# New orders of work for all engines, of the loads and of the PSUM banks

**Profile.** One profiled execution on the slowest core, in us unless ns is written; L12 is line 12 of the kernel. 1 busy time (PEld: TensorE's weight loads), 2 busy tenths in 40 slices (PEclk: granted clock), 3 DMA queues, 4 the chain that ended last, 5 costly groups with the idle time before them and its releaser, 6 DMA issues.

```text
span 127.2 us, 3470 instructions; the slowest of 8 cores (126.3 to 127.6 us)
## 1 busy us (share of the span) xinstructions
PE 115.3 (91%) x1200; PEld 95.0 (75%) x1200; DVE 99.4 (78%) x321; ACT 58.8 (46%) x160; POOL 37.5 (30%) x75
## 2 busy tenths in 40 slices
PE   6679999999999989999999988799986998969891
PEld 6668999998888767777786966597775987657660
DVE  0336988679989996989895998797997979894671
ACT  4011182375430045111836736565485699539900
POOL 0226988400270206000809502606080002000230
PEclk9999988888899999999999999999999999999999
DMA  4899999999710000000000000000000000000022
GB/s 92 182 286 305 321 305 316 355 356 332 294 57 0 0 3 5 0 5 0 0 5 0 0 5 0 0 8 0 0 0 5 0 8 3 0 5 0 0 82 82
DMA packets 3184, 10.87 MB, mean 85 GB/s; under 512 B 352, under 2 KB 1120, under 8 KB 2912
## 3 DMA queue, kind: packets, MB, share of 16 engines
q1 hardware_dynamic: 3168, 10.67, 27.0%
HBM read 10.14 MB, written 0.52 MB: 84 GB/s over the span
## 4 chain that ended last, share of the span: by engine, by line
PE 62%; DVE 19%; issue 8%; DMA 6%; SPq 1%; DVEq 1%; POOL 1%; ACT 0%; ACTq 0%
PE bank L955 40%; PE bank L988 7%; DVE held L765 6%; DMA held<-data 6%; PE bank L1016 5%; PE bank L998 4%; PE bank L960 3%; DVE c_smx L772 2%; SPq L320 1%; PE bank L1005 1%; DVE c_zy L808 1%; DVE c_yt L821 1%; DVE c_stats L652 1%; DVE c_ty L793 1%; PE bank L1129 1%
## 5 line engine op out<-in xcount | busy, mean ns | idle before, releaser
L453 ACT ACTIVATE held<-bank 128x512 f32<-128x512 f32 x32 | 16.7, 609 | 9.1 <-PE bank L1005 9.1
L765 DVE SCALAR_TENSOR_TENSOR held<-bank,b_wt,held 128x256 f32<-128x256 f32 x32 | 15.3, 481 | 1.5 <-PE bank L955 0.3
L955 PE MATMUL bank<-held 128*128 128x128 f32 (+1 forms) x80 | 13.7, 319 | 1.9 <-DMA held<-data 1.8
L955 PEld LDWEIGHTS bank<-held 128*128 128x128 f32 x80 | 11.5, 205 | 2.9 <-DMA held<-data 2.5
L955 PE MATMUL bank<-we_h,b_th 128*128 128x512 f32 x32 | 11.6, 445 | 0.0
L955 PE MATMUL bank<-we_h,b_tl 128*128 128x512 f32 x32 | 10.2, 400 | 0.0
L955 PE MATMUL bank<-we_l,b_th 128*128 128x512 f32 x32 | 10.2, 399 | 0.0
L772 DVE TENSOR_REDUCE c_smx<-bank 128x4 f32<-128x512 f32 x16 | 10.0, 679 | 0.1
L772 DVE TENSOR_REDUCE e_smx<-bank 128x4 f32<-128x512 f32 x16 | 10.0, 677 | 0.1
L947 DVE SCALAR_TENSOR_TENSOR d_wx<-held,d_e 128x512 f32 x12 | 8.6, 739 | 1.8 <-issue 0.9
L955 PE MATMUL bank<-d_t,d_wx 128*128 128x128 f32 x64 | 8.9, 284 | 0.1
(11 more groups left out here) (168 smaller groups left out, 272.2 us busy)
## 6 DMA issues: line engine op xcount, KB each, us to landing
held<-data SPq DMA_DIRECT2D x1, 3072.0 KB, 25.5
held<-data SPq DMA_DIRECT2D x4, 512.0 KB, 11.0
held<-data SPq DMA_DIRECT2D x5, 256.0 KB, 8.7
held<-data SPq DMA_DIRECT2D x3, 384.0 KB, 8.1
held<-data SPq DMA_DIRECT2D x1, 1024.0 KB, 14.9
held<-data SPq DMA_DIRECT2D x1, 640.0 KB, 26.5
out<-e_out SPq DMA_DIRECT2D x4, 128.0 KB, 1.8
held<-data SPq DMA_DIRECT2D x1, 320.0 KB, 6.4
```

Of the source, the lines that this page charges most:

```text
L453: nc.scalar.activation(pt[s][g][:, :, :], tiles(psum(f"{s}_u{g}", t)), ACT.Exp).then_inc(sem[f"{s}_u.free"], 1)
L765: nc.vector.scalar_tensor_tensor(stream[t], psum(s[:4], t)[:, i * D:(i + 1) * D], b_wt[now][:, e:e + 1], stream[t], ALU.mult, ALU.add).the ...
L955: return nc.tensor.matmul(dst, lhs, rhs, start=k == 0, stop=k == last)
```

**Old kernel.**

| | before |
|---|---|
| time, median of 3 runs (lowest to highest) | 129.52 us (129.45 to 130.02) |
| profiled execution: its time | 129.38 us |
| its span, slowest core (all cores) | 127.6 us (126.3 to 127.6) |
| PE busy, one core's page of 127.2 us | 115.3 us (91%) |
| DVE busy | 99.4 us (78%) |
| ACT busy | 58.8 us (46%) |
| POOL busy | 37.5 us (30%) |
| chain that ended last, by engine | PE 62%, DVE 19%, issue 8%, DMA 6% |
| DMA rate of the third to sixth 1/40 of the span | 286, 305, 321, 305 GB/s |

**Reference program.**

```python
# step a: retention without softmax; the weight falls with distance
x = x + tanh(g_xattn[0]) * ((xpos(ln(x) @ Wq.T) @ xpos(ctx @ Wk.T).T * decay) @ (ctx @ Wv.T))
# step b: the top 2 of 8 experts for each token
gate = softmax(ln(x) @ Wg + bg); top-2, made to sum to 1
x = x + tanh(g_ffn[0]) * sum_e gate[:, e] * (ln(x) @ We[e].T + be[e])
# step c: 16-head softmax attention; keys from ctx, queries from x, values are ctx
x = x + tanh(g_xattn[1]) * ((softmax(q @ k.T / 4) @ ctx) @ Wc.T + bc)
# step d: for each batch, the mean token picks the top 2 of 4 experts, which are mixed into Wq, Wk, Wv
logits = relu(mean(ln(x)) @ Wg1 + bg1) @ Wg2 + bg2; weights = softmax(top 2)
W = sum_e weights[e] * W[e]     # for q, k and v
# step e: 16-head softmax attention with these, then Wo
x = x + tanh(g_ffn[1]) * (softmax(q @ k.T / 4) @ v @ Wo + bo)
```

**Patch.** SCHEDULE and BANK are replaced; no function changes, and every core does the same products, reductions, exponentials and loads. What changes:

- TensorE: other orders throughout. Four `idle` steps stay at the start, two move into the later part.
- Loads: x2 and q go ahead of the tables `turn`, k1 and we3 ahead of we1, c1 and rows ahead of we2 and q1, and mix is last.
- Between VectorE and GpSimd: a_nm.0, a_nm.2, a_qa.0, b_lo.3, we_lo3 and d_nm.0 go to GpSimd; a_ka.0, a_nm.3, c_nm.1 to c_nm.3, e_z2.0 and e_z2.2 go to VectorE, e_z2.1 to GpSimd.
- Banks: newly given to all products.

The lists of TensorE, GpSimd and the loads are whole; those of ScalarE, VectorE and the banks are cut.

```diff
 SCHEDULE = {
     "pe": """
-        idle.0 idle.1 idle.2 idle.3 idle.4 idle.5 a_k.0 a_tr.0 a_k.1 a_k.2 a_tr.1 a_q.0 a_q.1 a_k.3 a_r.0 a_v.0 a_v.1 a_r.1 a_tr.2
-        a_tr.3 a_o.0 a_o.1 a_q.2 a_v.2 a_v.3 a_q.3 c_k.0 b_tr.0 b_tr.1 c_k.1 b_g.0 b_g.1 c_k.2 a_r.2 a_r.3 b_m1.0 a_o.2 a_o.3 b_w.0
-        b_w.1 b_m0.0 b_be.0 b_be.1 b_m2.0 b_m3.0 b_tr.2 b_tr.3 b_m0.1 b_g.2 b_g.3 b_m2.1 b_m1.1 b_m1.2 b_m3.1 c_tr.0 b_w.2 b_m0.2
-        c_q.0 b_w.3 b_be.2 b_m2.2 c_s.0 c_tr.1 b_be.3 b_m1.3 c_q.1 b_m3.2 c_s.1 c_mt.0 b_m0.3 c_ua.0 c_ub.0 b_m2.3 c_mt.1 b_m3.3
-        c_tr.2 c_v.0 c_q.2 c_ua.1 c_ub.1 c_o.0 c_s.2 c_tr.3 c_k.3 c_q.3 c_v.1 d_tr.0 c_mt.2 c_s.3 c_ua.2 c_ub.2 d_h.0 c_o.1 d_lg.0
-        c_v.2 c_mt.3 c_ua.3 c_ub.3 d_tr.1 c_o.2 d_h.1 d_q.0 c_v.3 d_lg.1 d_k.0 d_v.0 c_o.3 d_tr.2 e_s.0 d_h.2 d_k.1 d_lg.2 d_q.1
-        d_v.1 d_tr.3 e_s.1 e_mt.0 e_ua.0 e_ub.0 d_h.3 d_k.2 d_q.2 d_lg.3 e_v.0 e_mt.1 e_ua.1 e_ub.1 d_q.3 e_s.2 d_k.3 d_v.2 e_v.1
-        e_s.3 e_mt.2 e_ua.2 e_ub.2 e_ua.3 e_mt.3 d_v.3 e_ub.3 e_v.2 e_o.0 e_o.1 e_v.3 e_o.2 e_b.3 e_o.3
+        idle.0 idle.1 idle.2 idle.3 a_k.0 a_k.1 a_tr.0 a_k.2 a_tr.1 a_q.0 a_q.1 a_v.0 a_v.1 a_tr.2 a_k.3 a_q.2 a_r.0 a_r.1 a_tr.3
+        a_o.0 a_o.1 c_k.0 c_k.1 a_q.3 b_tr.0 b_tr.1 a_v.2 b_g.0 b_g.1 a_v.3 a_r.2 a_r.3 b_m0.0 a_o.2 b_m1.0 b_w.0 b_w.1 a_o.3 b_be.0
+        b_be.1 b_m2.0 b_m3.0 b_tr.2 b_tr.3 b_m0.1 b_g.2 b_m2.1 b_g.3 b_m1.1 b_m3.1 b_m1.2 c_tr.0 b_w.2 c_k.2 c_q.0 b_be.2 b_m0.2
+        b_m2.2 c_tr.1 c_s.0 c_q.1 b_m3.2 b_w.3 c_s.1 b_m1.3 b_be.3 c_mt.0 b_m0.3 c_ua.0 c_ub.0 b_m2.3 b_m3.3 c_v.0 c_tr.2 c_ua.1
+        c_mt.1 c_q.2 c_ub.1 c_o.0 c_s.2 c_tr.3 c_k.3 c_q.3 c_v.1 c_mt.2 d_tr.0 c_s.3 c_ua.2 c_ub.2 d_h.0 c_o.1 d_lg.0 c_v.2 c_mt.3
+        c_ua.3 c_ub.3 idle.4 d_tr.1 c_o.2 d_h.1 c_v.3 d_lg.1 d_k.0 d_q.0 d_v.0 c_o.3 d_tr.2 d_k.1 e_s.0 d_h.2 d_q.1 d_lg.2 d_v.1
+        d_tr.3 e_s.1 e_mt.0 d_h.3 e_ua.0 e_ub.0 d_k.2 d_q.2 d_lg.3 e_ua.1 e_mt.1 e_v.0 e_ub.1 d_q.3 d_k.3 e_s.2 e_v.1 d_v.2 e_s.3
+        idle.5 e_mt.2 e_ua.2 e_ub.2 e_ua.3 e_mt.3 d_v.3 e_v.2 e_ub.3 e_o.0 e_o.1 e_v.3 e_b.3 e_o.2 e_o.3
     """,
     "act": """
-        a_tr.0 a_tr.1 a_v.0 we_hi0.0 a_v.1 a_tr.2 gates.0 we_hi1.0 a_tr.3 a_v.2 a_v.3 b_tr.0 b_tr.1 b_hi.0 we_hi2.0 c_k.0 b_e.0
...
-        e_p0.2 e_p1.2 e_p2.2 e_mt.3 e_p3.2 e_yb.0 e_yb.1 d_v.3 e_p0.3 e_p1.3 e_p2.3 e_p3.3 e_yb.2
+        a_tr.0 a_tr.1 a_tr.2 a_v.0 a_v.1 we_hi0.0 a_tr.3 gates.0 c_k.0 b_tr.0 b_tr.1 c_k.1 a_v.2 b_hi.0 b_e.0 we_hi1.0 b_e.1 a_v.3
...
+        e_p0.2 e_p1.2 e_p2.2 e_p3.2 e_mt.3 e_yb.0 e_yb.1 d_v.3 e_p0.3 e_p1.3 e_p2.3 e_p3.3 e_yb.2
     """,
     "dve": """
-        warm.0 a_st.0 a_ag.0 a_nm.0 a_st.1 a_ag.1 a_k.0 a_st.2 a_nm.1 a_ag.2 a_k.1 a_st.3 a_q.0 a_ag.3 a_qa.0 a_q.1 a_nm.2 a_qa.1
...
-        d_c0.3 d_w0.3 e_z0.0 d_w1.3 d_c2.2 d_c1.3 d_w2.3 d_b0.3 d_b1.3 e_z1.0 e_m0.2 e_m1.2 e_m2.2 e_m3.2 e_z0.1 e_mh.2 e_ml.2
-        e_m0.3 e_m1.3 e_m2.3 e_m3.3 d_c2.3 e_mh.3 e_ml.3 e_z1.1 e_z3.0 e_z2.1 e_z3.1 e_z0.2 e_z1.2 e_z3.2 e_o.0 e_o.1 e_z0.3 e_z1.3
-        e_z2.3 e_z3.3 e_o.2 e_o.3
+        warm.0 a_st.0 a_ag.0 a_st.1 a_ag.1 a_st.2 a_ag.2 a_nm.1 a_k.0 a_ka.0 a_q.0 a_k.1 a_st.3 a_ag.3 a_q.1 a_qa.1 a_k.2 a_nm.3
...
+        e_z0.0 d_w0.3 d_w1.3 e_z1.0 d_b0.3 d_w2.3 d_b1.3 e_z2.0 d_c2.2 e_m0.2 e_m1.2 e_m2.2 e_m3.2 e_z0.1 e_mh.2 e_m0.3 e_ml.2
+        e_m1.3 e_m2.3 e_m3.3 d_c2.3 e_z1.1 e_mh.3 e_ml.3 e_z3.0 e_z3.1 e_z0.2 e_z1.2 e_z2.2 e_o.0 e_o.1 e_z3.2 e_z0.3 e_z1.3 e_z2.3
+        e_z3.3 e_o.2 e_o.3
     """,
     "pool": """
-        a_ve.0 a_rs.0 a_ve.1 a_rs.1 a_ka.0 a_ka.1 fill.0 a_ve.2 a_ve.3 a_rs.2 a_rs.3 a_nm.3 we_lo0.0 a_ka.3 b_ve.0 b_ve.1 b_rs.0
-        b_rs.1 a_qa.3 b_ve.2 b_ve.3 b_rs.2 b_rs.3 select.0 c_ve.0 c_rs.0 c_ve.1 c_rs.1 c_nm.1 c_ve.2 c_rs.2 c_nm.2 c_xb.0 c_ve.3
-        c_rs.3 c_nm.3 c_xb.1 d_xb.0 d_ve.0 d_rs.0 c_xb.2 c_xb.3 d_ve.1 d_rs.1 d_nm.1 d_ve.2 d_rs.2 d_nm.2 d_ve.3 d_rs.3 d_nm.3
-        d_xb.1 e_z2.0 e_z2.2 d_xb.2 d_xb.3
+        a_ve.0 a_rs.0 a_nm.0 a_ve.1 a_rs.1 a_ve.2 a_rs.2 a_nm.2 a_qa.0 a_ka.1 a_ve.3 a_rs.3 fill.0 we_lo0.0 b_ve.0 b_ve.1 b_rs.0
+        b_rs.1 a_qa.3 a_ka.3 select.0 we_lo3.0 b_ve.2 b_ve.3 b_rs.2 b_rs.3 c_ve.0 c_rs.0 b_lo.3 c_ve.1 c_rs.1 c_ve.2 c_xb.0 c_xb.1
+        c_rs.2 c_ve.3 c_rs.3 c_xb.2 d_ve.0 d_rs.0 d_nm.0 c_xb.3 d_ve.1 d_rs.1 d_nm.1 d_ve.2 d_rs.2 d_nm.2 d_ve.3 d_rs.3 d_nm.3
+        e_z2.1 d_xb.0 d_xb.1 d_xb.2 d_xb.3
     """,
     "sp": """
-        in_x0.0 in_ctx0.0 in_x1.0 in_turn.0 in_x2.0 in_q.0 in_x3.0 in_v.0 in_we0.0 in_we1.0 in_q1.0 in_we2.0 in_k1.0 in_vp.0
-        in_we3.0 in_rows.0 in_mix.0 in_c1.0 e_out.0 e_out.1 e_out.2 e_out.3
+        in_x0.0 in_ctx0.0 in_x1.0 in_x2.0 in_q.0 in_turn.0 in_v.0 in_x3.0 in_we0.0 in_k1.0 in_we3.0 in_we1.0 in_vp.0 in_c1.0
+        in_rows.0 in_we2.0 in_q1.0 in_mix.0 e_out.0 e_out.1 e_out.2 e_out.3
     """,
 }
...
 BANK = {
-    "idle": "7 7 7 7 7 7", "a_k": "0 2 3 7", "a_tr": "1 4 5 6", "a_q": "5 6 1 5", "a_r": "1 4 5 0", "a_v": "0 2 4 2",
-    "a_o": "0 3 1 4", "c_k": "7 6 2 6", "b_tr": "0 3 6 1", "b_g": "1 4 0 6", "b_m1": "3 3 5 5", "b_w": "7 5 4 1", "b_m0": "0 7 7 6",
...
-    "e_u": "6245 3570 3705 4612", "e_v": "2 0 0 7", "e_o": "3 5 4 0",
+    "idle": "7 7 7 7 3 5", "a_k": "0 1 3 0", "a_tr": "2 4 4 4", "a_q": "5 6 5 6", "a_v": "7 2 7 4", "a_r": "1 6 5 0",
+    "a_o": "7 2 2 5", "c_k": "3 1 0 2", "b_tr": "4 5 3 5", "b_g": "2 3 6 3", "b_m0": "6 0 1 6", "b_m1": "1 5 7 0", "b_w": "7 3 6 7",
...
+    "e_u": "4561 2536 6350 7241", "e_v": "4 3 5 3", "e_o": "0 6 7 5",
 }
```

More of the change, by code:

```diff
@@ L78 @@
[L78 to L81, removed]
@@ L82 @@
-        e_p0.2 e_p1.2 e_p2.2 e_mt.3 e_p3.2 e_yb.0 e_yb.1 d_v.3 e_p0.3 e_p1.3 e_p2.3 e_p3.3 e_yb.2
+        a_tr.0 a_tr.1 a_tr.2 a_v.0 a_v.1 we_hi0.0 a_tr.3 gates.0 c_k.0 b_tr.0 b_tr.1 c_k.1 a_v.2 b_hi.0 b_e.0 we_hi1.0 b_e.1 a_v.3
+        b_hi.1 we_hi2.0 we_hi3.0 b_w.0 b_w.1 b_tr.2 b_tr.3 b_hi.2 b_e.2 c_tr.0 b_hi.3 b_w.2 c_q.0 b_e.3 c_k.2 c_tr.1 c_q.1 b_w.3
+        c_mt.0 c_p0.0 c_p1.0 c_p2.0 c_p3.0 c_tr.2 c_mt.1 c_q.2 c_p0.1 c_p1.1 c_p2.1 c_p3.1 c_tr.3 c_k.3 c_q.3 c_mt.2 d_tr.0 c_p0.2
+        c_p1.2 c_p2.2 c_p3.2 d_e.0 c_mt.3 c_p0.3 c_p1.3 d_tr.1 c_p2.3 c_p3.3 d_e.1 d_k.0 d_q.0 d_tr.2 d_k.1 d_q.1 d_v.0 d_tr.3 d_e.2
@@ L83 @@
+        d_v.1 e_mt.0 e_p0.0 e_p1.0 e_p2.0 e_p3.0 d_q.2 d_e.3 e_mt.1 d_k.2 e_p0.1 e_p1.1 e_p2.1 e_p3.1 d_q.3 d_k.3 d_v.2 e_mt.2
+        e_p0.2 e_p1.2 e_p2.2 e_p3.2 e_mt.3 e_yb.0 e_yb.1 d_v.3 e_p0.3 e_p1.3 e_p2.3 e_p3.3 e_yb.2
     """,
     "dve": """
-        warm.0 a_st.0 a_ag.0 a_nm.0 a_st.1 a_ag.1 a_k.0 a_st.2 a_nm.1 a_ag.2 a_k.1 a_st.3 a_q.0 a_ag.3 a_qa.0 a_q.1 a_nm.2 a_qa.1
-        a_k.2 a_ka.2 a_r.0 a_r.1 a_k.3 a_o.0 a_o.1 b_st.0 b_st.1 a_q.2 b_ag.0 b_ag.1 we_lo1.0 b_nm.0 a_qa.2 b_nm.1 a_q.3 b_lo.0
@@ L87 @@
[L87 to L98, removed]
@@ L99 @@
-        d_c0.3 d_w0.3 e_z0.0 d_w1.3 d_c2.2 d_c1.3 d_w2.3 d_b0.3 d_b1.3 e_z1.0 e_m0.2 e_m1.2 e_m2.2 e_m3.2 e_z0.1 e_mh.2 e_ml.2
-        e_m0.3 e_m1.3 e_m2.3 e_m3.3 d_c2.3 e_mh.3 e_ml.3 e_z1.1 e_z3.0 e_z2.1 e_z3.1 e_z0.2 e_z1.2 e_z3.2 e_o.0 e_o.1 e_z0.3 e_z1.3
-        e_z2.3 e_z3.3 e_o.2 e_o.3
+        warm.0 a_st.0 a_ag.0 a_st.1 a_ag.1 a_st.2 a_ag.2 a_nm.1 a_k.0 a_ka.0 a_q.0 a_k.1 a_st.3 a_ag.3 a_q.1 a_qa.1 a_k.2 a_nm.3
+        a_r.0 a_r.1 a_q.2 a_o.0 a_o.1 b_st.0 b_st.1 b_ag.0 b_ag.1 a_qa.2 b_nm.0 b_nm.1 a_ka.2 a_k.3 a_q.3 b_g0.0 b_g1.0 b_lo.0
@@ new lines @@
+        b_g0.1 b_g1.1 b_g2.0 b_g3.0 b_g2.1 b_g4.0 b_w0.0 b_g3.1 a_r.2 a_r.3 setup.0 we_lo1.0 b_g4.1 b_w1.0 b_w0.1 b_w1.1 b_w2.0
+        b_w2.1 b_lo.1 we_lo2.0 a_o.2 a_o.3 b_st.2 b_st.3 b_ag.2 b_be.0 b_ag.3 b_m0a.0 b_m0b.0 b_nm.2 b_nm.3 b_m1a.0 b_m1b.0 b_m2a.0
+        b_m2b.0 b_m3a.0 b_m3b.0 b_lo.2 c_st.0 b_be.1 b_m0a.1 b_g0.2 c_ag.0 b_g1.2 b_g2.2 b_m0b.1 b_m1a.1 b_g0.3 b_g3.2 b_g4.2 b_w0.2
+        b_w1.2 b_w2.2 c_nm.0 b_m1b.1 b_m2a.1 b_m2b.1 b_m3a.1 b_m3b.1 b_g1.3 setup_rows.0 c_st.1 b_be.2 c_ag.1 b_g2.3 b_g3.3 b_g4.3
@@ new lines @@
+        c_nm.1 b_m0a.2 b_m0b.2 b_w0.3 b_w1.3 b_m1a.2 b_m1b.2 b_w2.3 c_m0.0 c_m1.0 c_m2.0 c_m3.0 b_m2a.2 b_m2b.2 b_m3a.2 b_m3b.2
+        c_mh.0 c_ml.0 c_m0.1 c_m1.1 c_m2.1 c_m3.1 b_be.3 c_st.2 c_ag.2 c_mh.1 b_m0a.3 b_m0b.3 b_m1a.3 b_m1b.3 b_m2a.3 b_m2b.3 c_nm.2
+        b_m3a.3 b_m3b.3 c_ml.1 c_z0.0 c_z1.0 c_st.3 c_z2.0 c_z3.0 c_ag.3 c_nm.3 c_o.0 d_st.0 d_ag.0 c_m0.2 c_m1.2 c_m2.2 c_m3.2
+        c_mh.2 c_ml.2 c_z0.1 c_z1.1 c_z2.1 c_z3.1 c_m0.3 c_m1.3 c_m2.3 d_h.0 c_m3.3 d_hb.0 c_mh.3 c_o.1 c_ml.3 d_g0.0 d_g1.0 d_st.1
@@ new lines @@
+        d_g2.0 d_ag.1 d_i.0 c_z0.2 d_w0.0 c_z1.2 d_w1.0 c_z2.2 d_b0.0 c_z3.2 d_c1.0 d_c0.0 d_c2.0 d_h.1 c_o.2 d_hb.1 d_st.2 d_w2.0
+        d_ag.2 c_z0.3 d_g0.1 d_b1.0 c_z1.3 d_g1.1 c_z2.3 d_g2.1 c_z3.3 d_w0.1 d_i.1 d_c1.1 d_w1.1 d_c2.1 d_b0.1 c_o.3 d_w2.1 d_st.3
+        d_c0.1 d_ag.3 d_b1.1 e_m0.0 d_h.2 d_hb.2 e_m1.0 e_m2.0 d_g0.2 e_m3.0 d_g1.2 e_mh.0 d_g2.2 e_ml.0 d_i.2 e_m0.1 d_w0.2 d_h.3
+        e_m1.1 d_c1.2 d_c0.2 e_m2.1 e_m3.1 d_hb.3 e_mh.1 d_w1.2 d_w2.2 d_b0.2 d_g0.3 d_b1.2 e_ml.1 d_g1.3 d_g2.3 d_i.3 d_c0.3 d_c1.3
```

**Predicted.** TensorE was taken to bound the kernel, so only its waits could be won: start 0.5, middle 0.4 net, tail 0.3, about 1.2 us in sum, taking 129.5 to 128.3 us, range 126.6 to 130.2 us.

**Effect.** New time over old: 0.994, so faster.

| | before | after |
|---|---|---|
| time, median of 20 runs each, measured together | 129.72 us | 129.25 us |
| ratio, 95% interval | | 0.994 (0.9913 to 0.9968) |
| span of the profiled execution, slowest core (all cores) | 127.6 us (126.3 to 127.6) | 126.1 us (124.2 to 126.1) |

The change makes the kernel 0.6% faster, about 0.8 us (0.4 to 1.1 by the interval).

A forecast was written before the change was run, and what follows sets the result against it.

The forecast's parts named there:

- TensorE bounds the kernel and only its waits can be won: Whole kernel: TensorE never rests from 12 to 44 us, its matmuls stay the same, so only its waits can be won.
- The start wins 0.5 us: At the start: tables "turn" load behind x2 and q, ending TensorE's load waits about 0.6 us earlier; 0.5 us counted.
- both waits for loads: At the start: TensorE waits 1.18 us and 0.43 us for loads; both were to end about 0.6 us earlier.
- The middle wins 0.4 us net: From 80 us on: TensorE idles 3.7 us in three windows; the new order wins part of it, 0.4 us net.
- The fear that the moved idle steps cost 0.76 us each: From 80 us on: each idle step moved there costs 0.76 us unless it falls into a wait.
- The tail wins 0.3 us: In the tail: batch 2's division is shorter on VectorE than GpSimd, first two outputs come earlier; 0.3 us counted.
- The way to a slower time: Late windows: VectorE reaches maxima later, moved idle steps (1.5 us) displace work; about 130.4 us; slower by over 0.5%: 0.18.

**Why the prediction was partly right and partly wrong.**

**What decided the time.** The main cause of the gain is one wait of TensorE in attention e, batch 2, that went: it is worth 0.74 us of the 0.9 us by which the last 45 us of the kernel got shorter. In the kernel before, the turned maxima went into bank 5 and the repeated scores right behind them wanted banks 3, 7, 0 and 5, so they stood until ScalarE had copied the maxima out. In the new kernel the maxima have a bank that these scores do not use. Timeline of TensorE and ScalarE, before (core 3) and after (core 4), with the turning of the maxima (L1129), ScalarE's copy (L469) and the repeated scores (L998):

```profile
110.92 0.30 PE L1129 MATMUL bank<-held,e_mxw 128*128 128x128 f32 x1
111.25 0.63 ACT L469 ACTIVATE e_mxt<-bank,held 128x128 fp32r<-128x128 f32 x2 [1.45 <-PE bank L1129]
112.24 1.12 PE L998 MATMUL bank<-e_qt,e_km 32*128 32x128 f32 x29 [1.02 <-DVE e_smx L772]
```

```profile
110.97 0.30 PE L1129 MATMUL bank<-held,e_mxw 128*128 128x128 f32 x1 [0.34 <-DVE e_mxw L786]
111.20 1.17 PE L998 MATMUL bank<-e_qt,e_km 32*128 32x128 f32 x32
111.31 0.63 ACT L469 ACTIVATE e_mxt<-bank,held 128x128 fp32r<-128x128 f32 x2 [1.89 <-PE bank L1129]
```

The scores follow the maxima after 0.23 us instead of 1.32 us. The row of before names VectorE's maxima as releaser, but by the lists of banks these scores need none of the maxima that VectorE was then taking; it was ScalarE's copy, ended at 111.88 us. With only that bank shared again in the new kernel, the last 45 us grew by 0.74 us and the kernel took 1.001 (0.997 to 1.006) of before. The bank needs the new orders too: with the repeated scores' bank exchanged for one of batch 3's scores in the old kernel, the end stayed where it was (1.003, 0.998 to 1.009). Nine banks are wanted at that point (four for the scores of batch 3 that are not yet read, one for the turned maxima, four for the repeated scores) and eight are there, so one is always shared, and the new order shares one that VectorE has read in time, because it takes the first maximum of batch 3 earlier; that part is read from the lists and the trace, and no run has that move alone. The gain belongs to the part behind 80 us as a whole: the new second part behind the old first one took 0.986 (0.974 to 0.998) of the kernel before, and the old second part behind the new first one kept its 45.0 us. The Trainium skill, "PSUM — Partial Sum Buffer", under its heading on bank collisions, has PSUM guarded by bank and quadrant, with the whole bank as the simple version. This kernel takes the simple version, and no run here shows a collision; but the trace agrees with what follows from it, that a group of four banks waits for the slowest reader of any of them.

**TensorE bounds the kernel and only its waits can be won: right.** From the first repeated scores of attention c (c_ua.0, at about 59 us) to the end of the last residual the gain is 1.2 us on the mean of the cores: 0.2 us up to the fourth (c_ua.3, at about 80 us), 1.0 us behind it (0.9 us on seven cores, 1.4 us on core 3). The work of TensorE between these marks is the same but for two idle steps more, so it is waits that went.

**The start wins 0.5 us: this step failed.** It said that both waits for loads would end 0.6 us earlier, and that taking two idle steps away "alone brings nothing", because x1 holds TensorE there. Neither came out. The first product with wq0, which follows these waits, started at 10.44 to 11.41 us before and at 10.00 to 12.01 us after, on the mean of the eight cores at 10.97 and 11.24 us. On core 3 it came earlier (10.90 instead of 11.41 us), on five others later.

What the missing idle steps brought is a slower clock. TensorE stood for 1.7 to 2.0 us in one piece on five of eight cores, and on three of these the granted clock was 0.50 or 0.51 between 8 and 10 us, the 1.2 GHz level. On one of them wq0's product started at 12.01 instead of 10.95 us. The Trainium skill, "TensorE: Matmul & The Clock Gate", Part 1, says that the clock drops to half after an idle stretch and comes back after a busy one; the trace agrees in direction, though waits of 1.71 and 1.72 us left the clock at 1.00 and one of 1.74 us did not. Over all traces 11 of 32 cores fell with four idle steps at the start and none of 32 with six.

Since the time is that of the slowest core, it is the cores that fall that count: the slowest reached c_ua.0 at 59.16 instead of 59.27 us, so 0.1 us is left of the 0.5 us. In other executions, without the 0.81 stretch of these two, the new start had nothing to show at c_ua.0 even where the clock held: 57.7 us on the mean of 10 cores, and 57.6 us on 6 cores with the two idle steps put back, against 57.6 us on 16 cores with the old start. The cores that fell came at 58.7 us. Over all 16 cores with four idle steps that is 0.4 us later than the old start (an estimate from these means), which would bring the 1.2 us behind c_ua.0 down to the 0.8 us measured. Where the lead of earlier loads is lost before c_ua.0 stays open, and what the start costs in the median time is not shown.

**The middle wins 0.4 us net: the size was off.** It asked how much of 3.7 us of waits would go, and took the chain from maxima to the second scores as fixed. That chain was held by a bank: c_ua.3 to the repeated scores of attention e, batch 2 (e_ua.2) got 1.0 us shorter (32.5 to 31.45 us), and with that one bank shared again it was 32.3 us. The fear that the moved idle steps cost 0.76 us each was unfounded: without them the last part took 44.03 us as with them (44.05 us).

**The tail wins 0.3 us, since the division of batch 2 leaves GpSimd: failed as put, small otherwise.** From e_ua.2 to the end the new kernel takes 12.6 us, the old one 12.5 us. So nothing that the division on VectorE may have won shows in the end. What the earlier first outputs did win is the store: on core 3 of before the last residual waited for one that took 4.0 us to land, and ended 0.5 us late; with the old tail that was seen on 4 of 20 cores at full clock (three of them with two banks exchanged in the old kernel), with the new one on none of 34, though there too a store took up to 3.9 us to land.

**The way to a slower time did not occur:** VectorE is busy 9.40 of 10 us between 90 and 100 us and takes three more normalisations, but the maxima of batch 2 were turned at the same distance behind c_ua.3 as before (31.2 us in both).

The sum was 1.2 us against a measured 0.8 us (0.4 to 1.1): the middle gave more than was counted (0.9 us against 0.4), the start and the tail less. That the forecast came near is in part luck, as errors of opposite sign met in the sum, and the bank that decided the time is not in it.

**What to carry to other kernels.**

When an instruction group claims several PSUM banks at once, list who used each bank last: a small product placed directly ahead of it, in one of its banks, turns an independent group into one that waits for that product's reader. Products of zeros ahead of the first load are worth their place until the data is there; shortening them is free only if the wait that they leave does not let the clock fall. And a mean over cores hides what the slowest one does, so read the start on every core: in 19 executions of the new kernel the slowest core's span lay 1.2 us above the mean of the eight, in 15 later ones of the old kernel 0.8 us.

**What the runs showed of the hardware.**

- The granted clock fell to about 0.5 (1.2 GHz) behind waits of TensorE that summed to 1.6 to 2.6 us between 4.4 and 8.4 us, on 11 of 32 cores of kernels with four idle steps. The length of the longest wait does not decide it: one core fell behind waits of 1.06 and 0.55 us, and others kept 1.00 behind a single wait of 1.79 or 2.13 us. Behind six idle steps waits of 1.17 and 0.68 us, or of 1.51 us, left it at 1.00, as on all 32 cores with six.
- The stretch at 0.81 of the kernel before (15 to 23 us long, begun at 15 to 19 us) was there after the change as well (11 to 15 us long), and the clock was back at 1.00 behind it although TensorE did not rest (on core 0 of before it is busy for 15.00 of the 15 us at 0.81 and for 11.00 of the next 11 us at 1.00). It was absent on the cores at full clock of all six experiments, so the starts of marks can be compared only within one of these two groups.
- The second of the four 128 KB stores took 3.0 to 4.0 us to land on 26 of 64 cores, where the others mostly took 1.7 to 2.1 us.
- Distances between marks behind c_ua.3 repeat within 0.1 us from core to core at one clock, save where a residual waits for a store, so the traces resolve 0.1 us where the times, with 127.9 to 129.6 us for the new kernel with the bank shared again, do not.
